# A graph network kernel: the order of the edge-attribute loads, a record store in three pieces, and row comparisons moved ahead

## The edit

The attribute loads go out in the order columns 0 to 200, 400 to 806, 200 to 400 (before: 400 to 806, 0 to 200, 200 to 400). The sigmoids on ScalarE take the same order, and the store of the records is issued in three pieces, each after its sigmoid. On VectorE the comparisons of the first three groups of half rows stand ahead of the block that waits for ScalarE's third small result; the fourth group stands behind that block, then the sum over ScalarE's part, then the last three groups.

```diff
--- before.py
+++ after.py
@@ -231,7 +231,7 @@
                     pool.indirect_dma_start(rows[n], None, lines,
                                             bass.IndirectOffsetOnAxis(ap=at[:, n:n + 1], axis=0)).then_inc(s_rows[g], 16)
             nc.gpsimd.memset(k["passed"][:, :, :], 0.0).then_inc(s["iota"], 1)
-            pool.wait_ge(s["stored"], 32)
+            pool.wait_ge(s["stored"], 64)
             pool.wait_ge(s["find"], 8)
             for g, (j0, j1) in enumerate(GROUPS[:PROMPT]):
                 for n in range(2 * j0, 2 * j1):
@@ -248,7 +248,7 @@
             sp.wait_ge(s["zero"], 6)
             edges(sp, srci, src, s["src"])
             sp.wait_ge(s["kept"], 16)
-            for (c0, c1), landed in zip(THIRDS[2:] + THIRDS[:2], ("attr2", "attr", "attr1")):
+            for (c0, c1), landed in zip((THIRDS[0], THIRDS[2], THIRDS[1]), ("attr", "attr2", "attr1")):
                 for lo, hi in SPANS:
                     sp.dma_start(attr[lo:hi, c0:c1, :], edge_attr[lo * T:hi * T, :].rearrange("(p t) a -> p t a", t=T)[:, c0:c1, :]
                                  ).then_inc(s[landed], 16)
@@ -258,13 +258,16 @@
             sp.wait_ge(s["tail"], 2)
             sp.dma_start(rec_dram[EP:EP + P, :], tail_row[:]).then_inc(s["stored"], 16)
             sp.wait_ge(s["edge"], 11)
-            sp.wait_ge(s["sigmoid"], 3)
-            sp.dma_start(rec_dram[0:EP, :].rearrange("(p t) f -> p t f", p=P), rec[:, :, :]).then_inc(s["stored"], 16)
+            by_row = rec_dram[0:EP, :].rearrange("(p t) f -> p t f", p=P)
+            for c, done in ((0, 1), (2, 2), (1, 3)):
+                c0, c1 = THIRDS[c]
+                sp.wait_ge(s["sigmoid"], done)
+                sp.dma_start(by_row[:, c0:c1, :], rec[:, c0:c1, :]).then_inc(s["stored"], 16)
             sp.wait_ge(s["wht_act"], len(cuts) + 1)
             view = st_dram.rearrange("(j a h y) -> h j a y", j=NJ, a=2, h=2)
             for h in range(2):
                 sp.dma_start(view[h], st_rows[h:2 * NJ:2, :].rearrange("j (a y) -> j a y", a=2)).then_inc(k["starts"], 16)
-            sp.wait_ge(s["stored"], 32)
+            sp.wait_ge(s["stored"], 64)
             sp.wait_ge(k["starts"], 32)
 
         @block.scalar
@@ -322,12 +325,14 @@
             for g, (n0, n1) in enumerate(GATES):
                 act.wait_ge(s_rows[g], 16 * (n1 - n0))
                 sign_of(n0, n1)
-            act.wait_ge(s["scaled"], 2)
-            nc.scalar.activation(rec[:, THIRDS[2][0]:T, 1], x[:, THIRDS[2][0]:T], ACT.Sigmoid, bias=be[:]).then_inc(s["sigmoid"], 1)
-            for c in range(2):
+            for c in (0, 2, 1):
                 c0, c1 = THIRDS[c]
-                act.wait_ge(s["gate"], c + 1)
-                nc.scalar.activation(rec[:, c0:c1, 1], ps[:, 2 + c, 0:c1 - c0], ACT.Sigmoid, bias=be[:]).then_inc(s["sigmoid"], 1)
+                if c == 2:
+                    act.wait_ge(s["scaled"], 2)
+                else:
+                    act.wait_ge(s["gate"], c + 1)
+                gate_in = x[:, c0:c1] if c == 2 else ps[:, 2 + c, 0:c1 - c0]
+                nc.scalar.activation(rec[:, c0:c1, 1], gate_in, ACT.Sigmoid, bias=be[:]).then_inc(s["sigmoid"], 1)
             act.wait_ge(s["dense"], 80)
             for i in range(len(cuts)):
                 white(i)
@@ -496,6 +501,15 @@
             w(v.tensor_tensor(sq[:, :, :], whD[:, :, :], whD[:, :, :], ALU.mult))
             w(v.tensor_reduce(var[:], sq[:, :, :], AX.X, ALU.add))
 
+            def compare(g0, g1):
+                for g in range(g0, g1):
+                    n0, n1 = GATES[g]
+                    dve.wait_ge(s_rows[g], 16 * (n1 - n0))
+                    for n in range(n0, n1, 2):
+                        v.tensor_scalar(rows[n], rows[n], k["dval"][:, n:n + 1], 0.0, ALU.is_lt, ALU.add,
+                                        accum_out=found[:, n:n + 1]).then_inc(s["compared"], 1)
+
+            compare(0, 3)
             dve.wait_ge(s["exps"], 3)
             m(v.tensor_tensor(t8[:, 6:7], t8[:, 6:7], t8[:, 3:4], ALU.subtract))
             m(v.scalar_tensor_tensor(t8[:, 6:7], sp_[:], 0.0, t8[:, 6:7], ALU.max, ALU.add))
@@ -512,14 +526,10 @@
             w(v.tensor_scalar(nr[:], nr[:], 1e-18, None, ALU.max))
             w(v.reciprocal(rn[:], nr[:]))
             w(v.tensor_scalar(cap[:], nr[:], 1e8, None, ALU.mult))
-            for g, (n0, n1) in enumerate(GATES):
-                if g == 3:
-                    dve.wait_ge(s["scaled"], 1)
-                    v.tensor_reduce(x[:, THIRDS[2][0]:T], attr[:, THIRDS[2][0]:T, :], AX.X, ALU.add).then_inc(s["scaled"], 1)
-                dve.wait_ge(s_rows[g], 16 * (n1 - n0))
-                for n in range(n0, n1, 2):
-                    v.tensor_scalar(rows[n], rows[n], k["dval"][:, n:n + 1], 0.0, ALU.is_lt, ALU.add,
-                                    accum_out=found[:, n:n + 1]).then_inc(s["compared"], 1)
+            compare(3, 4)
+            dve.wait_ge(s["scaled"], 1)
+            v.tensor_reduce(x[:, THIRDS[2][0]:T], attr[:, THIRDS[2][0]:T, :], AX.X, ALU.add).then_inc(s["scaled"], 1)
+            compare(4, len(GATES))
             dve.wait_ge(s["compared"], NJ)
             dve.wait_ge(s["signed"], NJ)
             f(v.tensor_scalar(found[:, 1:2 * NJ:2], found[:, 1:2 * NJ:2], -0.5, LINE / 2.0, ALU.mult, ALU.add))
```

## The computation

```python
def reference(x, src, dst, edge_attr_16, edge_weight, edge_weight_n2, ...):
    h = relu(layernorm(x));  x = x + L0(h, src, dst, edge_weight, edge_weight_n2, ...)
    h = relu(layernorm(x));  x = x + L1(h, src, dst)
    h = relu(layernorm(x));  x = x + L2(h, src, dst, ...)
    h = relu(layernorm(x));  x = x + L3(h, src, dst, edge_attr_16, ...)

# L0
sc = softplus(deg_coeff[0] * edge_weight_n2 + deg_coeff[1])
base = edge_weight * sc * (row != col)         # times a similarity of Wh[row] and Wh[col]
# L3
gate = sigmoid(edge_attr_16 @ W_edge + b_edge)[:, 0]
summed = segment_sum(gate[:, None] * xp[col], row)
```

## Baseline

| quantity | value |
|---|---|
| time, median of 3 runs | 972.65 us (970.4 to 977.22) |
| the profiled execution | 970.56 us, span 968.9 us |
| busy over the span | PE 85%, DVE 86%, ACT 63%, POOL 21% |
| first work after the barrier | 86.7 us |
| one even half row compared on VectorE | 0.55 us from start to start |
| sigmoid of 406 columns, of 200 columns | 0.86 us, 0.53 us |
| store of the records issued | 69.36 us |

### One profiled run, no edit

How to read it: one execution, slowest core, us unless ns; L and a number is a source line. 1 busy time by engine, 2 the same in 40 slices (tenths; PEclk the granted TensorE clock), 3 DMA queues, 4 the chain that set the end, 5 groups by cost and what they waited for, 6 DMA issues and landing times. The chain is left out here.

```text
span 968.9 us, 33791 instructions
## 1 busy us (share of the span) xinstructions
PE 824.2 (85%) x14318; PEld 585.6 (60%) x14318; DVE 831.3 (86%) x1187; ACT 611.0 (63%) x2095; POOL 202.1 (21%) x376
## 2 busy tenths in 40 slices
PE   1694659988889988998989898859999998998996
PEld 0561535555555554555555555459999998985543
DVE  8884879999999999999998899755765797798996
ACT  0873558788777877888777787629999952011000
POOL 5826812232222322223222232020000000000000
PEclk9797679999999999999999999979999999997998
DMA  8943237567765776757775567899200000985993
GB/s 195 217 130 56 61 72 170 140 173 180 167 169 138 181 173 166 169 147 188 172 177 144 138 171 171 205 370 396 97 2 2 2 1 1 374 307 179 356 423 94
DMA packets 44059, 161.72 MB, mean 167 GB/s; under 512 B 13892, under 2 KB 16534, under 8 KB 40182
## 3 DMA queue, kind: packets, MB, share of 16 engines
q1 hardware_dynamic: 34054, 133.22, 44.8%
q0 software_dynamic: 8192, 25.07, 13.4%
q10 hardware_dynamic: 1648, 1.11, 0.5%
HBM read 76.00 MB, written 63.72 MB: 144 GB/s over the span
## 5 line engine op out<-in xcount | busy, mean ns | idle before, releaser
L1224 PEld LDWEIGHTS b_ps<-b_mv,b_soh 64*128 64x128 bf16 x9600 | 161.2, 95 | 128.5 <-DVE b_mv L1088 66.4
L1224 PE MATMUL b_ps<-b_mv,b_soh 64*128 64x50 bf16 (+1 forms) x9600 | 184.2, 189 | 61.1 <-DVE b_mv L1088 37.3
L1518 PE MATMUL b_ps<-layers_u,layers_c 128*128 128x192 bf16 x2500 | 210.6, 247 | 9.0 <-DVE layers_u L1826 6.6
L1518 PEld LDWEIGHTS b_ps<-layers_u,layers_c 128*128 128x128 bf16 x2500 | 207.6, 98 | 12.0 <-issue 8.8
L957 ACT ACTIVATE b_c_row<-b_ps 128x300 bf16<-128x300 f32 (+1 forms) x275 | 117.0, 425 | 50.9 <-PE b_ps L1224 48.8
L1088 DVE TENSOR_TENSOR b_mv<-b_mv,b_parts 128x2808 bf16<-128x2808 bf16 x100 | 145.9, 1459 | 1.6
L1715 ACT ACTIVATE k_passed<-layers_c 128x128 bf16<-128x128 bf16 x450 | 131.4, 294 | 0.0
L977 ACT ACTIVATE b_pos<-b_ps,k_coef 128x1024 f32<-128x1024 f32 x100 | 92.8, 928 | 60.6 <-PE b_ps L1224 56.0
L1127 DVE TENSOR_TENSOR b_y<-b_sim,b_ps 128x512 f32<-128x512 f32 (+1 forms) x175 | 109.4, 627 | 18.8 <-PE b_ps L1281 11.6
L1083 DVE TENSOR_TENSOR b_soh<-k_numbers,b_bits 128x2304 bf16<-128x2304 bf16 x100 | 122.8, 1228 | 0.0
L1224 PE MATMUL b_ps<-b_unit,b_wh_b 64*128 64x512 f32 (+1 forms) x350 | 97.8, 601 | 10.9 <-ACT b_fld L943 6.5
(11 more groups left out here) (274 smaller groups left out, 1065.3 us busy)
## 6 DMA issues: line engine op xcount, KB each, us to landing
layers_c<-g_blocks SPq DMA_DIRECT2D x25, 1600.0 KB, 9.2
c_blocks<-b_c_row SPq DMA_DIRECT2D x25, 800.0 KB, 3.6
g_blocks<-b_g_row SPq DMA_DIRECT2D x48, 400.0 KB, 5.5
g_blocks<-head_odd SPq DMA_DIRECT2D x48, 400.0 KB, 5.7
layers_c<-c_blocks SPq DMA_DIRECT2D x12, 1600.0 KB, 18.5
k_passed<-b_sent POOLq DMA_DIRECT2D x24, 768.0 KB, 7.0
prep_attr<-in_edge_attr SPq DMA_DIRECT2D x1, 2842.0 KB
prep_attr<-in_edge_attr SPq DMA_DIRECT2D x2, 1400.0 KB
```

Of the source, the lines that this page charges most:

```text
L1224: return nc.tensor.matmul(out, lhsT, rhs, start=start, stop=True, skip_group_check=True)
L1518: return nc.tensor.matmul(out_, lhsT, rhs, start=start, stop=True, skip_group_check=True)
```

## Forecast, written ahead of the run

The prediction took the preparation before the barrier near 86 us, its end set by the record store and six gathers, as the bound: 972.65 + 4.8 (late sigmoids) - 1 (piecewise store) = 976.5 us, range 970.5 to 981.

## Timing with the edit

The edit cost 0.73% of the run time.

The changed kernel took 981.81 us (median of 22 runs, 975.44 to 986.86), the kernel before 974.1 us in the same comparison (22 runs, 970.4 to 979.42). The ratio is 1.0073, 95% interval 1.0055 to 1.0091: slower by about 7 us. The profiled execution took 979.12 us, its span is 977.5 us.

The account below looks back on a forecast made before the run.

Parts of the forecast that it names:

- the slip that it was built on: Preparation before the barrier: last sigmoid 4.8 us late; gathers, ScalarE's evacuations and the barrier slip by about 4 us.
- ScalarE's scaling begins near 46.7 us and the last sigmoid ends near 74.1: ScalarE in the preparation: scaling begins near 46.7 instead of 36.96 us; last sigmoid ends about 74.1 instead of 69.3.
- The chain of steps on ScalarE and VectorE: Preparation: scaling ends at 61.1 us, VectorE's reduction begins 4.1 us later at 65.2 and ends at 72.1, then two sigmoids.
- TensorE gains only 1 us: TensorE's second attribute part, before the barrier: last load lands at 56.7, products run 11.0 us to about 67.7, not 68.7.
- The store in pieces gives back about 1 us: Record store ahead of the first gather: issuing it piecewise returns about 1 us, an estimate; the whole store took 4.8.
- The end of the stage is set by the record store and the gathers: Preparation before the barrier near 86 us: record store and six gathers set its end; time lost there reaches the kernel's end unreduced.
- The prediction let the bias and row evacuations slip with the sigmoids: ScalarE's bias and row evacuations, behind the sigmoids, slip by about 4 us, and with them the barrier.
- The strongest way to a kernel that is not slower: ScalarE's attributes land nearer 42 than 46.7 us, as row gathers take less of the DMA engines early: 972.5 us.

## Review

### Why the prediction was wrong

The prediction was 976.5 us, a slip of about 4 us; measured were 981.81 us against 974.1, a slip of about 7 us, just beyond the upper bound of 981. The direction came out right by luck: the slip that it was built on, of the sigmoids, the record store and the gathers, did not come (the first gather started 0.2 us sooner), and the time was lost in a place where the prediction had no term, TensorE's clock.

**The main cause, which the prediction did not have.** The new order lets TensorE finish its attribute products at 63.35 us, while ScalarE, which must empty the two buffers of the next products, is busy with signs and sigmoids until 70.1. TensorE does two bias products, then idles for 5.41 us. Its granted clock falls from 1.00 to 0.50 and stays there to past 80 us, and the ten passes of the other bias products take 7.62 us instead of the 4.28 us that they took with the gap filled. ScalarE waits for them, the row products follow late and slow too, and the barrier comes at 91.89 instead of 86.70 us. With six useless products in the idle stretch and all else unchanged, the clock stayed at 1.00, the barrier was at 86.83 us, and the ratio to the kernel before was 1.0023 (0.9993 to 1.0053) instead of 1.0073. With the old load order put back, the rest of the change kept, it was 1.0003 (0.997 to 1.0035). So of the measured 7 us, 5.2 are at the barrier, and 5.1 of these were gone once the idle stretch was filled and the clock stayed up; some 2 us behind the barrier are not explained.

The Trainium skill, "TensorE: Matmul & The Clock Gate", section "Part 1: The HAM clock gate", says that an idle TensorE falls to 1.2 GHz and that activity brings it back to 2.4 GHz. The trace agrees: 1.00 until the gap, 0.50 behind it, and 1.00 again past 80 us, more than 10 us after TensorE had gone back to work.

**"ScalarE's scaling begins near 46.7 us and the last sigmoid ends near 74.1": mis-sized.** Scaling began at 43.40, since the second load landed 3.3 us earlier than the sum of bytes had it, and the last sigmoid ended at 70.10. In other executions with the new order that load landed at 43.5 and 45.0, and with the old order the same bytes had landed at 46.8, 45.9 and 45.0. The sigmoid's table load also began at 67.28, not 70.8. The slip of the sigmoids was 0.8 us, not 4.8. The chain of steps on ScalarE and VectorE was the right one: the sum over ScalarE's part started 4.0 us after the scaling ended (57.67 to 61.66), where 4.1 had been reckoned. (The prediction's sum comes to 73.5 with the two sigmoids that it names; the 74.1 fits only with the first part's sigmoid, 0.53 us, as well.)

**"TensorE gains only 1 us": wrong.** Its second part ended at 63.35 us, where 67.7 had been forecast, because its load had landed by 52.3 instead of 56.7. Some 0.8 us of this lay in the reading: the landing of the tail row's store stood for the load's, and where both show, the store lands 0.8 to 0.9 us behind (53.1 against 52.32 with the idle stretch filled, 55.1 against 54.24 with only the order of loads and sigmoids changed). This is the step that mattered: it was taken as a gain of no use, when finishing early opened the idle stretch.

**"The store in pieces gives back about 1 us": right.** From the end of the last sigmoid to the first gather pass 3.84 us (70.10 to 73.94) instead of 4.85 (69.28 to 74.13). It is of no use here.

**"The end of the stage is set by the record store and the gathers": wrong after the change.** The first gather starts 0.2 us sooner than before, the last one is issued at 82.05, and yet the barrier comes 5.2 us later. In the changed kernel ScalarE's row evacuations end at 86.34, after everything else in the stage and 5.55 us before the barrier opens; before the change they ended at 81.38, 5.3 us before it opened, close to GpSimd's last gather (82.54). In all six profiles the barrier opens 4.9 to 5.6 us behind the end of these evacuations, while the distance from the end of the last gather's issue ranges from 3.6 to 8.9. The prediction let the bias and row evacuations slip with the sigmoids by about 4 us. They started 0.1 us late (69.94 against 69.86) and ended 5.0 us late (86.34 against 81.38), by their own slow products.

**The strongest way to a kernel that is not slower came in, without its result.** ScalarE's attributes landing nearer 42 than 46.7 us were to bring the time back to 972.5. They landed at 43.4, and TensorE's earlier end then did the harm. Whether the row gathers were the reason, as the prediction had it, no run tested.

### What to carry to other kernels

When a change makes an engine finish early, ask what it does next and what frees its buffers: an early TensorE that then waits for ScalarE can lose its clock, and the work behind the gap pays. Compare the granted clock of each stretch before and after, not only starts and ends. If such a gap can't be closed by moving the emptying forward, filling it with products of no use is a test that takes one edit, and here it took back 5.1 us of 5.2 at the end of the stage.

### What the runs showed of the hardware

**The clock did not come back soon.** In the changed kernel TensorE was busy 7.54 of 7.60 us from 70.6 on, all at 0.50, and reached 1.00 only past 80 us. With only the order of loads and sigmoids changed, and the store and the comparisons as before, TensorE idled for 7.16 us, and behind that it was granted 0.50 from 74.3 to past 86. So a gap of 5 to 7 us cost more than 10 us at half clock. The products there were of 512 columns in f32 (one of 128), with short waits for buffers between them.

**The attribute products gain next to nothing from the full clock.** They read one of 16 attributes, so each column lies 64 bytes from the next. Stretches of the kernel before, these products alone (us, TensorE busy and count, weight loads busy and count, granted clock, DMA share, GB/s):

```profile
46.80:51.80 5.00, 5.00 (x15) 4.63 (x16) 0.50 1.01 199
...
57.80:62.80 5.00, 5.00 (x17) 3.03 (x16) 1.00 0.02 6
62.80:67.80 5.00, 5.00 (x16) 3.08 (x15) 1.00 0.00 0
```

Fifteen to seventeen passes of 200 columns run in 5 us at either level, while the dense bias products do feel it: the same ten passes took 4.28 us at 1.00 and 7.62 us at 0.50. Worked out per column, as an estimate (the ten dense passes have 4352, eight of 512 and two of 128), dense and strided products are alike at half clock, 1.8 and 1.7 ns, and differ at full clock, 1.0 against 1.5 ns. So at full clock something other than the array's pace limits the strided ones; that it is the stride was not tried. The Trainium skill, "SBUF — State Buffer", section "Door 1: The DMA port swizzle (why `[64,N]` ≈ `[32,N]`)", says that accesses crossing to a new 16-byte line pay a penalty. That would fit; no run here shows it.
